# A two-layer interaction network on eight cores: tile 0's split units as float32 matmuls on the raw weights, more gathers ahead, fewer later

## The chip, the cores and the metric

The kernel runs on all 8 cores of one Trainium2 chip, each core with its own eighth of the batch and no exchange between cores. The metric is the device time of the slowest core in microseconds (us).

## What is computed

The inputs are 1024 samples with 32 table indices each, 32 embedding tables of 64 columns, 16 dense values a sample and the weights. The reference, cut to what matters:

```python
e = stack([tbl_f[ids[:, f]] for f in range(32)], axis=1)          # (1024, 32, 64)
# layer i of two: hidden is e in the first, 64 rows of y0 in the second
z = einsum('bhd,bfd->bhfd', hidden, x).reshape(B, H * 32, 64)      # all products of rows
y = relu(einsum('bcd,oc->bod', z, w_i) + b_i)                      # 128 outputs
hidden, direct = y[:, :64], y[:, 64:]                              # last layer: all direct
h = concat([direct0.sum(-1), y1.sum(-1), dense_ctx], axis=1)       # 64 + 128 + 16
out = relu(relu(h @ W_top1 + b_top1) @ W_top2 + b_top2) @ W_top3
```

## The kernel before, in words

Each core has 128 samples, worked on in 16 tiles of 8 samples, so that a tile has 8 x 64 = 512 columns. For every tile the program does the following; all of it is written out by hand as one instruction list for each engine, with semaphores between them, so the order in the code is the order in which an engine works.

- **Gather.** GpSimd (POOL) fetches the embedding rows with 32 indirect DMAs (`gather(n)`, L315 to L320), two for a tile. The row numbers are the ids plus the start of each table, added once by POOL (L307 to L313). 14 gathers are issued first (`FIRST_GATHERS`), then POOL waits until tiles 0 and 1 have been spread (L364), then come 10 more up to `EARLY_GATHERS` = 24, and the last 8 are laid between POOL's other work of the tiles 1 to 6 (`gather_late`, `LATE`).
- **Spread.** SyncE (SP) writes each tile's rows to memory (`write_x`, L293) and loads them back in rotated order into `xrot` (`load_x`, L267) and `xoth` (`load_other`, L298). Tiles 0 and 1 are spread by TensorE instead (`spread_x`, L838).
- **First layer.** VectorE (DVE) makes the products `z0` for the next tile (`products0`, L653), TensorE (PE) multiplies them in float32 (`layer0(t+1)`, L772, four matmuls on L784), and a last small matmul adds 16 pairs that stand alone: from `za_early` (tiles 0 and 1, L787), from `za` (tiles 2 and 3, made by POOL in `products_alone_late`, L329), or from a stack in `zps` for the later ones (L796). A stack is made for a set of three tile pairs: POOL multiplies (`products_set`) and later subtracts (`low_set`), ScalarE (ACT) rounds between the two, and SP copies it into place in `stack_pair(n)` (L395), once per pair of tiles.
- **Second layer.** Its products fall into a plain half unit, which is multiplied as float32 (`layer1_plain`), a mixed half unit, and three split units i = 0, 1, 2 of four 128 x 512 blocks each. A split unit of tile t goes through four steps: DVE multiplies `z` (`products1(i, t)`, L698), ACT rounds it to float32r in `zh` (`round1`, L526), PE multiplies `zh` with the high and the low part of the weights (`layer1_high`, eight float32r matmuls, L828), POOL subtracts `zl = z - zh` (`low1`, L326), and PE multiplies `zl` with the high part (`layer1_low`, four matmuls, L834). For unit 1 (`FIRST`) of tiles 0 and 15 and for unit 2 of tile 15 DVE does the subtraction (L704).
- **Weights.** The second layer's raw weights `w1s` are loaded into the memory of `z[:, 2]`; ACT and DVE make the high and low parts `w1h` and `w1l` from them before tile 0's unit 2 is written there.

The order of tile 0 and tile 1 on PE, around which the change is made:

```python
layer1_high(FIRST, 0); layer1_high(0, 0); mixed_lows(0); layer1_low(FIRST, 0); layer1_high(2, 0)
for t in range(1, TILES):
    layer0(t + 1)
    if t == 1: layer1_low(0, 0)
    layer1_plain(t); layer1_low(2, t - 1); layer1_high(0, t); layer1_high(1, t)
    layer1_low(0, t); mixed_highs(t); layer1_high(2, t); mixed_lows(t); layer1_low(1, t)
```

At the end come three small dense layers (L896 to L917).

## Time and profile before

| | us |
|---|---|
| median of 3 runs | 290.36 (290.13 to 292.15) |
| time of the profiled execution | 286.21 |
| its span on the slowest core, core 5 | 284.4 (cores 281.3 to 284.4) |
| busy in the span: PE / POOL / DVE / ACT | 271.4 / 245.4 / 232.5 / 206.8 |

The span runs from the first to the last instruction of a core. The profiled execution took 286.21 us, 1.8 us more than the span of its slowest core, and 4.15 us less than the median of the runs without a profile. A busy PE is one with a matmul under way; the waits of each engine are read from the timeline and the chain of waits.

### The profile page before, as it was taken

To read this page: it belongs to the slowest core of one execution; us is meant where nothing else is said; L and a number is where in the kernel's file an instruction comes from. 1 tells how busy PE (TensorE), PEld (TensorE's weight loads), DVE (VectorE), ACT (ScalarE), POOL (GpSimd) and SP (SyncE) were. 2 spreads that over 40 slices of the span, in tenths; PEclk is the share of its full clock that TensorE was granted. 3 is DMA by queue.
4 is the path that set the end of the run, shared out by engine and by line. 5 is a ranking of instruction groups with operands and counts; after the bars stand their busy time and mean duration, and the time that the engine had idled before them with its cause. 6 is when DMAs were issued, how large, how long until landed. Compare 5 with 4: busy or idle time off the path is not lost.

```text
span 284.4 us, 3096 instructions; the slowest of 8 cores (281.3 to 284.4 us)
## 1 busy us (share of the span) xinstructions
PE 271.4 (95%) x958; PEld 176.9 (62%) x958; DVE 232.5 (82%) x167; ACT 206.8 (73%) x229; POOL 245.4 (86%) x87
## 2 busy tenths in 40 slices
PE   5998988999999999999999999999999999999995
PEld 2432455574857567675748576767667685858774
DVE  2176897998784999998979979499999999979731
ACT  2065759796786679896959878957989989898503
POOL 5780789899999999999999999989999999999400
PEclk9999997999999999999999999999999999999999
DMA  5699999899029999894954933999999792000000
GB/s 118 111 239 242 218 217 254 197 211 207 9 55 205 248 259 286 219 191 90 220 105 96 211 75 71 212 224 215 238 221 221 187 219 76 2 0 0 0 0 0
DMA packets 22385, 43.88 MB, mean 154 GB/s; under 512 B 13601, under 2 KB 14130, under 8 KB 18530
## 3 DMA queue, kind: packets, MB, share of 16 engines
q1 hardware_dynamic: 20162, 40.54, 63.4%
q10 hardware_dynamic: 1184, 2.10, 2.9%
q0 software_dynamic: 1024, 1.05, 2.2%
q8 instruction: 7, 0.11, 0.2%
q14 instruction: 8, 0.07, 0.1%
HBM read 40.27 MB, written 2.10 MB: 149 GB/s over the span
## 4 chain that ended last, share of the span: by engine, by line
PE 57%; POOL 18%; issue 17%; ACT 6%; DVE 1%; another core or an unknown queue 1%; POOLq 0%; ACTq 0%
PE y L828 18%; POOL zl L326 14%; PE y L784 11%; PE y L834 10%; PE y L808 6%; PE y L855 3%; PE y L815 3%; POOL rows L317 3%; PE y L821 1%; ACT topA L509 1%; ACT zh L526 1%; ACT xrot L548 1%; PE y L848 1%; PE y L796 1%
## 5 line engine op out<-in xcount | busy, mean ns | idle before, releaser
L326 POOL TENSOR_TENSOR zl<-z,zh 128x2048 fp32r<-128x2048 f32 x45 | 205.6, 4603 | 3.5 <-ACT zh L526 2.0
L526 ACT ACTIVATE zh<-z 128x2048 fp32r<-128x2048 f32 x48 | 91.8, 1913 | 36.5 <-DVE z L698 31.9
L698 DVE TENSOR_TENSOR z<-topA,xrot 128x2048 f32<-128x2048 f32 x48 | 109.6, 2285 | 10.5 <-POOL zl L326 7.2
L828 PE MATMUL y<-zh,w1h 128*128 128x512 f32 x192 | 75.6, 394 | 2.3 <-ACT zh L526 2.0
L828 PE MATMUL y<-zh,w1l 128*128 128x512 f32 x192 | 75.4, 393 | 0.0
L509 ACT ACTIVATE topA<-y,cols 32x512 f32<-32x512 f32 (+1 forms) x96 | 62.2, 648 | 5.1 <-remote 2.6
L834 PE MATMUL y<-zl,w1h 128*128 128x512 f32 x192 | 58.3, 426 | 2.3 <-POOL zl L326 2.3
L784 PE MATMUL y<-z,w 128*128 128x512 f32 x128 | 58.6, 601 | 0.3 <-issue 0.3
L834 PEld LDWEIGHTS y<-zl,w1h 128*128 128x128 f32 x192 | 35.6, 188 | 18.1 <-issue 7.9
L317 POOL DMA_INDIRECT rows<-in_table,table_rows x32 | 33.3, 1040 | 14.6 <-issue 7.4
L828 PEld LDWEIGHTS y<-zh,w1h 128*128 128x128 f32 x192 | 36.2, 189 | 11.1 <-ACT zh L526 2.4
L784 PEld LDWEIGHTS y<-z,w 128*128 128x128 f32 x128 | 24.5, 193 | 27.0 <-issue 25.9
L828 PEld LDWEIGHTS y<-zh,w1l 128*128 128x128 f32 x192 | 36.3, 189 | 7.6
L659 DVE TENSOR_TENSOR z<-other,xrot 128x2048 f32<-128x2048 f32 x14 | 31.9, 2281 | 8.4 <-issue 4.4
L808 PE MATMUL y<-zp,w1p 128*128 128x512 f32 x64 | 30.3, 595 | 0.0
L679 DVE TENSOR_TENSOR zp<-topA,xrot 128x1024 f32<-128x1024 f32 x16 | 19.4, 1214 | 2.7 <-ACT topA L509 2.7
L808 PEld LDWEIGHTS y<-zp,w1p 128*128 128x128 f32 x64 | 12.0, 190 | 12.6 <-issue 11.7
L685 DVE TENSOR_TENSOR topA<-topA,xrot 128x1024 f32<-128x1024 f32 x16 | 19.5, 1221 | 0.0
L692 DVE TENSOR_TENSOR zml<-topA,zmh 128x1024 fp32r<-128x1024 f32 x16 | 19.4, 1213 | 0.0
L519 ACT ACTIVATE y<-y,cols 128x512 f32<-128x512 f32 x16 | 10.6, 662 | 10.2 <-PE y L834 9.8
L715 DVE TENSOR_REDUCE sum_high<-y 128x8 f32<-128x512 f32 x16 | 11.0, 690 | 6.9 <-ACT y L519 6.9
L533 ACT ACTIVATE zmh<-topA 128x1024 fp32r<-128x1024 f32 x16 | 16.1, 1008 | 0.1
(70 smaller groups left out, 178.0 us busy)
## 6 DMA issues: line engine op xcount, KB each, us to landing
xrot<-x_rows SPq DMA_DIRECT2D x120, 256.0 KB, 6.9
xoth<-x_rows SPq DMA_DIRECT2D x56, 64.0 KB, 6.8
x_rows<-rows SPq DMA_DIRECT2D x32, 64.0 KB, 7.2
zps<-zqh SPq DMA_DIRECT2D x12, 64.0 KB, 2.0
z<-in_w ACTq DMA_DIRECT2D x1, 640.0 KB
rows<-in_table,table_rows POOLq DMA_INDIRECT x32, 8.3
...
```

The source lines that it names most:

```text
L317: pool.indirect_dma_start(out=rows[:, t, g, :], out_offset=None, in_=table, in_offset=bass.IndirectOffsetOnAxis(ap=table_rows[:, n:n + 1], ...
L326: nc.gpsimd.tensor_tensor(zl[:, i, :, :], z[:, i, :, :], zh[:, i, :, :].bitcast(F32), ALU.subtract).then_inc(z_low[i], 1)
L509: nc.scalar.activation(left[dst:dst + n, i, :], first_layer(t)[DIRECT + h:DIRECT + h + n, :], ACT.Relu, bias=bias0[DIRECT + h:DIRECT + h + ...
L526: nc.scalar.activation(zh[:, i, :, :], z[:, i, :, :], ACT.Copy).then_inc(z_high[i], 1)
L659: nc.vector.tensor_tensor(z0[:], view(other[:], 0, [[0, UNIT], [1, N]]), xrot[:, s, 0:UNIT, :], ALU.mult).then_inc(z0_made, UNIT)
L679: nc.vector.tensor_tensor(zp[:], hidden[:, 0:PLAINS, :], x[:, 0:PLAINS, :], ALU.mult).then_inc(plain_made, 1)
L685: nc.vector.tensor_tensor(zm, hidden[:, PLAINS:UNIT, :], x[:, PLAINS:UNIT, :], ALU.mult).then_inc(mixed_made, 1)
L698: nc.vector.tensor_tensor(z[:, i, :, :], hidden, x, ALU.mult).then_inc(z_made[i], 1)
L784: nc.tensor.matmul(y, w0[:, j, :], z0[:, j, :], start=(j == 0), stop=False)
L808: mm = nc.tensor.matmul(y1[:, t % 2, :], w1p[:, j, :], zp[:, j, :], start=(j == 0), stop=False)
L828: mm = nc.tensor.matmul(y1[:, t % 2, :], w[:, i, j, :], zh[:, i, j, :], start=False, stop=False)
L834: mm = nc.tensor.matmul(y1[:, t % 2, :], w1h[:, i, j, :], zl[:, i, j, :], start=False, stop=(i == NSPLIT - 1 and j == UNIT - 1))
```

## The change

- `layer1_first` is new: the three split units of tile 0 are no longer rounded and subtracted. Each is four float32 matmuls of the raw product with the raw weights `w1s`. So tile 0 has no `round1`, no `low1`, no `layer1_high` and no `layer1_low`, and all `z_high`, `z_low` and `low_done` counts start one tile later.
- The raw weights lie in `z[:, 2]` and must stay until tile 0 is done, so unit 2 of tile 0 is written into `z[:, 1]` once PE has multiplied unit 1 from there (`z_first`, and the new waits on `high_done` in `products1`).
- On PE tile 0 becomes: mixed highs, unit 1, unit 0, mixed lows, unit 2. `layer1_low(0, 0)` and `layer1_low(2, 0)` of the tile 1 stretch are gone.
- 28 gathers come early instead of 24, so four stand between POOL's other work instead of eight.
- DVE adds the row numbers between its second and its third memset, in place of POOL.
- On ACT `place_other(2)` comes ahead of tile 1's outputs with no `round1` before it.
- On SP `stack_pair(n)` moves from the start of an iteration to behind `load_x(u, [0])`.

```diff
--- before.py
+++ after.py
@@ -59,12 +59,12 @@
 PAIR_ROWS = HALF * PAIR_TILES
 STACK = 3 * PAIR_ROWS
 FIRST_GATHERS = 14
-EARLY_GATHERS = 24
+EARLY_GATHERS = 28
 EARLY_WRITES = 6
 SET_WRITES = 10
 WRITE_AHEAD = 8
 
-LATE = (0, 1, 2, 3, 4, 6, 8)
+LATE = (0, 1, 2, 3, 4)
 WARM = 7
 KIND_ALONE = UNIT
 KIND_STACK = UNIT + 1
@@ -135,6 +135,10 @@
         w1s = flat[:, 2, 0:NSPLIT * UNIT * OUT].rearrange("p (i j o) -> p i j o", i=NSPLIT, j=UNIT)
...
+        z_first = [z[:, 0, :, :], z[:, 1, :, :], z[:, 1, :, :]]
 
 
@@ -304,12 +308,6 @@
         @block.gpsimd
         def _(pool):
 
-            pool.wait_ge(ids_in, 16)
-            nc.gpsimd.tensor_tensor(
-                table_rows[:].rearrange("p (t g) -> p t g", g=GATHERS),
-                id_base[:, 0:GATHERS * TILES].rearrange("p (t g) -> p t g", g=GATHERS),
-                view(id_base[:], GATHERS * TILES, [[0, TILES], [1, GATHERS]]),
-                ALU.add).then_inc(rows_known, 1)
             pool.wait_ge(rows_known, 1)
 
             def gather(n):
@@ -321,8 +319,8 @@
 
             def low1(i, t):
 
-                pool.wait_ge(z_high[i], t + 1)
-                at_least(pool, low_done[i], t)
+                pool.wait_ge(z_high[i], t)
+                at_least(pool, low_done[i], t - 1)
                 nc.gpsimd.tensor_tensor(zl[:, i, :, :], z[:, i, :, :], zh[:, i, :, :].bitcast(F32),
                                         ALU.subtract).then_inc(z_low[i], 1)
 
@@ -365,9 +363,7 @@
             for n in range(FIRST_GATHERS, EARLY_GATHERS):
                 gather(n)
 
-            low1(0, 0)
             products_alone_late()
-            low1(2, 0)
             for t in range(1, TILES):
                 low1(0, t)
                 if t in SET_AT:
@@ -442,7 +438,8 @@
                     for copy in range(2):
                         write_x(sp, t + WRITE_AHEAD, copy)
                 n = t // PAIR_TILES + 1
-                if t % PAIR_TILES == 0 and ALONE <= PAIR_TILES * n < TILES:
+                stacked = t % PAIR_TILES == 0 and ALONE <= PAIR_TILES * n < TILES
+                if stacked and t + X_SLOTS >= TILES:
                     stack_pair(n)
                 if t + X_SLOTS < TILES:
                     u = t + X_SLOTS
@@ -464,6 +461,8 @@
                     sp.wait_ge(mixed_made, t + 1)
                     sp.wait_ge(z_made[1], t + 1)
                     load_x(sp, u, [0])
+                    if stacked:
+                        stack_pair(n)
                     if t == 0:
                         for w in range(EARLY_WRITES, SET_WRITES):
                             sp.wait_ge(gathered[w], 16 * GATHERS)
@@ -515,14 +514,17 @@
                                      bias=bias0[0:DIRECT, :]).then_inc(direct_relu, 1)
 
             def last_out(t):
-                act.wait_ge(low_done[NSPLIT - 1], t + 1)
+                if t:
+                    act.wait_ge(low_done[NSPLIT - 1], t)
+                else:
+                    act.wait_ge(high_done[NSPLIT - 1], 1)
                 nc.scalar.activation(y1[:, t % 2, :], y1[:, t % 2, :], ACT.Relu, bias=bias1).then_inc(last_relu, 1)
 
             def round1(i, t):
 
                 act.wait_ge(z_made[i], t + 1)
-                at_least(act, high_done[i], t)
-                at_least(act, z_low[i], t)
+                act.wait_ge(high_done[i], t)
+                at_least(act, z_low[i], t - 1)
                 nc.scalar.activation(zh[:, i, :, :], z[:, i, :, :], ACT.Copy).then_inc(z_high[i], 1)
 
             def round_mixed(t):
@@ -587,10 +589,8 @@
             act.wait_ge(x_copied, UNIT * SPREAD)
             hidden_out(0, 1)
             round_mixed(0)
-            round1(FIRST, 0)
-            round1(0, 0)
+            act.wait_ge(alone_made, SPREAD)
             place_other(2)
-            round1(2, 0)
             hidden_out(1, 0)
             direct_out(1)
             hidden_out(1, 1)
@@ -694,13 +694,18 @@
             def products1(i, t):
 
                 hidden, x = operands(SPLIT[i], t)
-                at_least(dve, z_low[i], t)
-                nc.vector.tensor_tensor(z[:, i, :, :], hidden, x, ALU.mult).then_inc(z_made[i], 1)
+                if t == 0 and i == 2:
+                    dve.wait_ge(high_done[FIRST], 1)
+                if t == 1:
+                    for m in ((0,), (2,), range(NSPLIT))[i]:
+                        dve.wait_ge(high_done[m], 1)
+                at_least(dve, z_low[i], t - 1)
+                nc.vector.tensor_tensor(z[:, i, :, :] if t else z_first[i], hidden, x, ALU.mult).then_inc(z_made[i], 1)
 
             def low1(i, t):
 
-                dve.wait_ge(z_high[i], t + 1)
-                at_least(dve, low_done[i], t)
+                dve.wait_ge(z_high[i], t)
+                at_least(dve, low_done[i], t - 1)
                 nc.vector.tensor_tensor(zl[:, i, :, :], z[:, i, :, :], zh[:, i, :, :].bitcast(F32),
                                         ALU.subtract).then_inc(z_low[i], 1)
 
@@ -718,6 +723,12 @@
 
             nc.vector.memset(turns[:], 0.0).then_inc(zeros_made, 1)
             nc.vector.memset(x32, 0.0).then_inc(zeros_made, 1)
+            dve.wait_ge(ids_in, 16)
+            nc.vector.tensor_tensor(
+                table_rows[:].rearrange("p (t g) -> p t g", g=GATHERS),
+                id_base[:, 0:GATHERS * TILES].rearrange("p (t g) -> p t g", g=GATHERS),
+                view(id_base[:], GATHERS * TILES, [[0, TILES], [1, GATHERS]]),
+                ALU.add).then_inc(rows_known, 1)
             nc.vector.memset(zq[:], 0.0).then_inc(zeros_made, 1)
             dve.wait_ge(w0_in, 16)
             nc.vector.tensor_tensor(w0[:, 0:FIRST_KINDS, :], w0_ab[:, 0, :, :], w0_ab[:, 1, :, :], ALU.add).then_inc(w0_folded, 1)
@@ -741,7 +752,6 @@
             products1(FIRST, 0)
             products1(0, 0)
             low_mixed(0)
-            low1(FIRST, 0)
             dve.wait_ge(w1_low, 2)
             products1(2, 0)
             for t in range(1, TILES):
@@ -821,15 +831,22 @@
                     mm = nc.tensor.matmul(y1[:, t % 2, :], w1mh[:, j, :], zml[:, j, :], start=False, stop=False)
                 mm.then_inc(mixed_low_done, 1)
 
+            def layer1_first(i):
+                pe.wait_ge(z_made[i], 1)
+                for j in range(UNIT):
+                    mm = nc.tensor.matmul(y1[:, 0, :], w1s[:, i, j, :], z_first[i][:, j, :], start=False,
+                                          stop=(i == NSPLIT - 1 and j == UNIT - 1))
+                mm.then_inc(high_done[i], 1)
+
             def layer1_high(i, t):
-                pe.wait_ge(z_high[i], t + 1)
+                pe.wait_ge(z_high[i], t)
                 for j in range(UNIT):
                     for w in (w1h, w1l):
                         mm = nc.tensor.matmul(y1[:, t % 2, :], w[:, i, j, :], zh[:, i, j, :], start=False, stop=False)
                 mm.then_inc(high_done[i], 1)
 
             def layer1_low(i, t):
-                pe.wait_ge(z_low[i], t + 1)
+                pe.wait_ge(z_low[i], t)
                 for j in range(UNIT):
                     mm = nc.tensor.matmul(y1[:, t % 2, :], w1h[:, i, j, :], zl[:, i, j, :], start=False,
                                           stop=(i == NSPLIT - 1 and j == UNIT - 1))
@@ -863,22 +880,19 @@
             layer0(1)
             pe.wait_ge(w1m_low, 1)
             mixed_highs(0)
-            pe.wait_ge(w1_low, 1)
-            layer1_high(FIRST, 0)
+            layer1_first(FIRST)
+            layer1_first(0)
+            mixed_lows(0)
+            layer1_first(2)
             pe.wait_ge(w1_low, 2)
-            layer1_high(0, 0)
-            mixed_lows(0)
-            layer1_low(FIRST, 0)
-            layer1_high(2, 0)
             for t in range(1, TILES):
                 if t + 1 == ALONE:
                     pe.wait_ge(wp_low, 1)
                 if t + 1 < TILES:
                     layer0(t + 1)
-                if t == 1:
-                    layer1_low(0, 0)
                 layer1_plain(t)
-                layer1_low(2, t - 1)
+                if t > 1:
+                    layer1_low(2, t - 1)
                 layer1_high(0, t)
                 layer1_high(1, t)
                 layer1_low(0, t)
```

PE, from the mixed highs of tile 0 to the start of tile 2's first layer. Before (L815 mixed highs, L828 highs, L821 mixed lows, L834 lows, L784 first layer; each L828 pair stands eight times in a row where the dots are):

```order
L815 MATMUL y<-zmh,w1mh 128x512
L815 MATMUL y<-zmh,w1ml 128x512
L828 MATMUL y<-zh,w1h 128x512
L828 MATMUL y<-zh,w1l 128x512
...
L821 MATMUL y<-zml,w1mh 128x512 x2
L834 MATMUL y<-zl,w1h 128x512 x4
L828 MATMUL y<-zh,w1h 128x512
...
L784 MATMUL y<-z,w 128x512 x4
L791 MATMUL y<-za,w 128x512
L834 MATMUL y<-zl,w1h 128x512 x4
L808 MATMUL y<-zp,w1p 128x512 x2
L834 MATMUL y<-zl,w1h 128x512 x4
```

And now, where L837 is the new `layer1_first` and the other lines have moved by ten or so:

```order
L825 MATMUL y<-zmh,w1mh 128x512
L825 MATMUL y<-zmh,w1ml 128x512
L837 MATMUL y<-z 128x512 x8
L831 MATMUL y<-zml,w1mh 128x512 x2
L837 MATMUL y<-z 128x512 x4
L794 MATMUL y<-z,w 128x512 x4
L801 MATMUL y<-za,w 128x512
L818 MATMUL y<-zp,w1p 128x512 x2
```

Twelve float32 matmuls stand where 24 highs and 12 lows of the split units stood, the last eight of those lows on both sides of L808.

POOL, from its first instruction of the program's own to the middle of tile 2. Before:

```order
L308 ISA
L308 TENSOR_TENSOR table_rows<-id_base 128x32
L317 DMA rows<-in_table,table_rows 128x64 x24
L326 TENSOR_TENSOR zl<-z,zh 128x2048
L334 TENSOR_TENSOR za<-xlow,xhigh 64x512
L326 TENSOR_TENSOR zl<-z,zh 128x2048 x2
L317 DMA rows<-in_table,table_rows 128x64
L326 TENSOR_TENSOR zl<-z,zh 128x2048 x3
L343 TENSOR_TENSOR zq<-xlow,xhigh 96x512
```

And now:

```order
L315 DMA rows<-in_table,table_rows 128x64 x28
L332 ISA
L332 TENSOR_TENSOR za<-xlow,xhigh 64x512
L324 TENSOR_TENSOR zl<-z,zh 128x2048
L315 DMA rows<-in_table,table_rows 128x64
L324 TENSOR_TENSOR zl<-z,zh 128x2048 x3
L341 TENSOR_TENSOR zq<-xlow,xhigh 96x512
```

Two subtractions of tile 0 and the add are gone, four gathers have come forward, and the row `ISA`, which the compiler sets ahead of POOL's first arithmetic instruction (it names the routine library that the engine uses), has moved from the start of the program to behind the 28th gather.

## Rows read from the trace of the kernel before

**Rows 1.** Chain in order of time, core 5: start us, us, what.
```profile
138.15 4.62 POOL zl L326
...
144.00 3.43 PE y L784 x8
...
158.94 3.43 PE y L784 x8
...
162.61 1.72 PE y L808 x4
164.33 0.92 PE y L834 x4
165.25 3.64 PE y L828 x16
```

**Rows 2.** Timeline, POOL from 28 us: start, us, engine, line, what [idle before].
```profile
28.33 0.94 POOL L317 DMA_INDIRECT rows<-in_table,table_rows  x1 [6.88 <-ACT xrot L548]
...
41.61 4.57 POOL L326 TENSOR_TENSOR zl<-z,zh 128x2048 fp32r<-128x2048 f32 x1
46.12 1.28 POOL L334 TENSOR_TENSOR za<-xlow,xhigh 64x512 f32<-64x512 f32 x1
53.27 4.61 POOL L326 TENSOR_TENSOR zl<-z,zh 128x2048 fp32r<-128x2048 f32 x1 [1.37 <-PE y L834]
59.03 13.67 POOL L326 TENSOR_TENSOR zl<-z,zh 128x2048 fp32r<-128x2048 f32 x3
72.67 1.28 POOL L343 TENSOR_TENSOR zq<-xlow,xhigh 96x512 f32<-96x512 f32 x1
74.11 0.98 POOL L317 DMA_INDIRECT rows<-in_table,table_rows  x1 [0.16 <-issue]
...
79.68 1.30 POOL L353 TENSOR_TENSOR zql<-zq,zqh 96x512 fp32r<-96x512 f32 x1
```

**Rows 3.** Timeline, PE of tiles 0 to 3.
```profile
30.16 3.60 PE L784 MATMUL y<-z,w 128*128 128x512 f32 x8
34.74 0.50 PE L815 MATMUL y<-zmh,w1mh 128*128 128x512 f32 x1
43.77 0.50 PE L828 MATMUL y<-zh,w1h 128*128 128x512 f32 x1 [1.99 <-ACT zh L526]
46.48 4.47 PE L784 MATMUL y<-z,w 128*128 128x512 f32 x8
64.73 3.60 PE L784 MATMUL y<-z,w 128*128 128x512 f32 x8
69.31 1.99 PE L808 MATMUL y<-zp,w1p 128*128 128x512 f32 x4
84.32 0.50 PE L796 MATMUL y<-zps,wp 96*128 96x512 f32 x1
```

**Rows 4.** Timeline, DVE and ACT of tiles 0 and 1.
```profile
31.75 4.49 DVE L698 TENSOR_TENSOR z<-topA,xrot 128x2048 f32<-128x2048 f32 x2 [1.01 <-ACT topA L509]
...
45.77 0.68 DVE L709 TENSOR_REDUCE sum_low<-y 64x8 f32<-64x512 f32 x1 [1.81 <-ACT y L514]
46.38 2.27 DVE L698 TENSOR_TENSOR z<-topA,xrot 128x2048 f32<-128x2048 f32 x1
48.69 1.91 ACT L526 ACTIVATE zh<-z 128x2048 fp32r<-128x2048 f32 x1 [0.26 <-DVE z L698]
```

**Rows 5.** Timeline, the first us.
```profile
2.64 0.24 POOL L308 TENSOR_TENSOR table_rows<-id_base 128x32 int32<-128x32 int32 x1 [2.20 <-DMA id_base<-in_ids]
3.34 8.21 PE L855 MATMUL y<-zq 128*128 128x512 f32 x14 [3.34 <-DVE zq L721]
```

**Rows 6.** Page, part 6: the gathers, the last figure us to landing.
```profile
rows<-in_table,table_rows POOLq DMA_INDIRECT x32, 8.3
```

**Rows 7.** Windows, core 5: from:to, us, PE busy, granted clock, DMA share, GB/s.
```profile
46.00:48.00 2.00, 2.00 (x4) 0.50 1.04 241
```

**Rows 8.** The view of the cores: span, mean granted clock.
```profile
core 0: 282.6 us, clock 1.000
```

## The prediction

> **What bounds the kernel now.** The page's first part, in the table above, has PE busy for 271.4 us and POOL for 245.4 of 284.4, and such averages over stages cannot say which of the two sets the time. The chain in order of time decides it. The last stretch in which it runs through POOL's subtractions is the one at 138.15 us; from 144.00 us, where PE starts the first layer of tile 8 (it works one tile ahead), it runs on PE alone to the last tile. There the next tile starts at 158.94, so a PE-bound tile lasts 14.94 us [rows 1]. The end, 284.4 us, is therefore 140.4 us after PE's start on tile 8. I call that start T8, and likewise T2 to T7; a change gains what T8 gains, as nothing behind it is touched.
>
> The timeline then shows why T8 is late. T2 is 46.48 and T3 is 64.73 [rows 3]; with T8 at 144.00 the six tiles took 97.5 us, where six times 14.94 is 89.6. POOL is the reason. It starts tile 1's first subtraction at 53.27 after its only wait there, 1.37 us, and from then on it works without a gap: three subtractions take 13.67, a gather among them adds 0.98 + 0.16, and tile 2's set adds 1.28 + 1.30 [rows 2]. That is 14.8 us for a tile with one gather and 17.4 for tile 2. In front of that, POOL spent 41.61 to 51.9 on tile 0's two subtractions and on `za`. PE itself waited 1.99 us for ACT's rounding in tile 0 [rows 3], and thereafter this core's granted clock was 0.50 at 46 to 48 us, the 1.2 GHz level [rows 7].
>
> **The change, part by part.** Core 5 is used throughout; times are from its span's start.
>
> *PE, tile 0.* A float32 unit costs what four float32 matmuls cost in the first layer, 3.43 us. A split unit costs half of the sixteen highs, 1.82, plus 0.92 for its lows, 2.74 [rows 1]. The float32 form is 0.7 us dearer, 2.1 us for three units. But it waits for a product alone, not for a rounding or a subtraction. PE starts the mixed highs at 34.74 [rows 3]; four of them at 3.64/16 are 0.9 us, so 35.65. Unit 1's and unit 0's products end at 31.75 + 4.49 = 36.24 [rows 4], unit 1's about half-way, so neither is late. Unit 1 to 39.1, unit 0 to 42.5, mixed lows 0.46 to 43.0. Unit 2's product now waits until PE has finished with unit 1: 39.3 + 2.27 = 41.6, 1.4 us ahead of need. Queued behind it on DVE are tile 2's `z0` and tile 1's products; they can begin at 41.6, as DVE's own subtraction is gone. Unit 2 ends at 46.5; 0.2 us for the changes between matmul kinds makes T2 = 46.7, as good as the old 46.48. The gain isn't here.
>
> *PE, tile 1.* Two groups of lows, 2 x 0.92, leave this stretch. A tile with a `za` matmul has 69.31 - 64.73 = 4.58 us from its start to the plain half unit, the others 162.61 - 158.94 = 3.67 [rows 1, 3], so tiles 2 and 3 cost 0.91 more than 14.94. Tile 1's stretch drops the lows of unit 2 of the tile before it, so it takes 14.94 + 0.91 - 0.91. If nothing waits: T3 = 61.6, T4 = 77.5, then 14.94 each, T8 = 137.3.
>
> *POOL.* The ten gathers from 28.33 took until 41.61, the usual spacing being 1.2 us. Four more end at 46.5, `za` takes 1.28, so POOL is free at 47.8 [rows 2]. PE asks for `za` at 46.7 + 3.5 = 50.2, so that is covered. The first subtraction of tile 1 waits for ACT. DVE makes its product after unit 2 (41.6), `z0` (of a product's form, 2.3) and a sum of 0.68, which itself waited 1.81 us for ACT before: 44.6 to 46.9, where it was 46.38 to 48.65; the rounding takes 1.91 [rows 4]. ACT is free for it, as three roundings went. So POOL starts at 48.8 instead of 53.27. From there, by the durations above: tile 2 at 63.7, tile 3 at 81.1, tile 4 at 95.9, then one more gather at tile 4, then 13.67 a tile, less than PE's 14.94.
>
> *Does POOL keep up?* PE needs unit 1's lows 0.91 us before the next T, and unit 0's at 3.67 + 1.72 + 0.92 + 3.64 = 9.95 behind a T [rows 1]. Tile 2's unit 1 is ready at 63.7 + 4.57 + 1.28 + 1.14 + 4.57 = 75.3, needed at 76.6. Tile 3's is ready at 81.1 + 4.57 + 1.14 + 4.57 = 91.4, needed at T5 - 0.91 = 91.5. It just holds, and from tile 5 on POOL gains 1.3 us a tile. The late gathers are four in place of eight, worth 4 x 1.14 to POOL; without that tiles 5 to 7 would not hold. I charge 0.1 us for near misses.
>
> *SP.* `stack_pair` used to stand in front of the loads and held them until the set's subtraction ended at 79.68 + 1.30 = 80.98; PE had its stack at 84.32, 3.34 us later [rows 2, 3]. Now the loads go first and the stack waits behind `load_x`, whose condition, DVE's product of unit 1, is met some 10 us before the set is ready. The set ends at 75.3 + 1.3 = 76.6, the stack is there at 79.9, and PE asks at T4 + 3.43 = 80.9. Cost nothing; if four loads of the queue stood in its way, about 2 us, once. The loads come earlier, and no step of the sum is paid for by that.
>
> *DVE's add.* POOL's took 0.24 us, and PE's first matmuls wait for DVE's third memset at 3.34 [rows 5]. A DVE form isn't in the trace; between nothing and 0.5 us. The memset moves by as much, and PE runs from there without a gap to 11.5. I take 0.2. The gathers start when they did.
>
> *The row `ISA`.* It used to fall in POOL's wait for the ids, which lasted 2.20 us [rows 5], so it cost at most 2.2, behind cover. Now it stands between the 28th gather and `za`. Between 0 and 2.2 us; POOL has 1.0 us to spare before 48.8, so the sum bears 0 to 1.2. Subtractions follow gathers in the old trace without any gap (41.61) [rows 2]; I take it as short, and 0.
>
> *Sum.* T8 goes from 144.00 to 137.3 + 0.1 + 0.2 = 137.6: 6.4 us less, 284.4 to 278.0 for the span, 286.21 to 279.8 for a profiled execution. The runs without a profile are 4.15 us above the profiled one; I carry the difference over as it is: 290.36 - 6.4 = 284.0 us.
>
> **The rivals.** A measurement of this kernel can tell about 1%, 2.9 us, from no change.
>
> *A routine load behind the gathers.* POOL stands still between the 28th gather and `za` for longer than it did at the start: more than the 2.2 us that were under cover there [rows 5], up to 8.3 us, which is what a transfer takes to land in this kernel [rows 6]. In the middle, 5.3 us, `za` ends at 46.5 + 5.3 + 1.3 = 53.1. PE stops in tile 2's first layer from 50.2 on, and POOL starts tile 1 4.3 us later than forecast, which passes on in full to T8, since tile 3 has no slack: 284.0 + 4.3 = 288.3 us. For it: the row moved there, to a time of full DMA queues. Against: at its old place it took less than 2.2. The Trainium skill (GPSIMD Engine Reference, Instruction dispatch) says that the first call to a freshly loaded kernel pays a load of its code of about 6 us that no profile instruction shows; by that figure, as an estimate, this case would be 289.0 us. The trace speaks against the figure for this row, since 6 us would not have fitted ahead of POOL's first arithmetic at 2.64 us [rows 5].
>
> *Tile 1 is supplied no sooner.* If the product of tile 1 starts at 46.38 as before, because of `high_done` or of an output of ACT in front of it, POOL starts at 50.6, 1.8 later. Gain 4.6: 285.8 us. A clock drop elsewhere ends near here too: at 0.50 the eight L784 rows took 4.47 instead of 3.60 [rows 3], and a drop twice that long costs 1.7: 285.7 us. Against: PE has no wait left in tile 0, and core 0, whose mean clock is 1.000 [rows 8], ran through the same program without a drop.
>
> *Slower.* The same row, if it first had to wait for the last gathers to land, 8.3 us [rows 6], and then fetched code through the same busy DMA engines for another 8.3: 16.6 us. POOL would start tile 1 at 46.5 + 16.6 + 1.3 = 64.4, 15.6 late, T8 = 153.2, 9.2 us slower: 299.6 us. It decides from the point where POOL is 6.4 late, that is a standstill of 7.4 us. For it: DMA share 1.04 at that time [rows 7]. Against: the old position showed next to nothing.
>
> *The change doesn't relieve POOL.* The four gathers that come forward cost 4 x 1.2 = 4.8, and the two subtractions that go 2 x 4.57 = 9.1, so 4.3 us remain, and the wait of 1.37 with it. This rival needs gathers twice as long, and has next to no chance of its own.
>
> **How the numbers follow.** Forecast, with its near misses, 284.0: 0.66. Tile 1 supplied no sooner or a clock drop, 285.8: 0.18. Routine load, 288.3: 0.10. Slower by the long standstill: 0.05. The last 0.01 is for what I don't see. Faster by over 1% means below 287.5: the first two cases nearly whole, 0.83. Within 1%: the load, and its shorter forms, 0.12. Slower: 0.05. The range: downwards PE's own limit, no charges at all, and the runs without a profile losing more to POOL than the profiled one did, 2 us below the forecast, 282.0; upwards the second case with the full 1.2 us of the `ISA` row on top, and a little of the load case, 287.6. The likeliest case alone is 282.5 to 285.3.
>
> **What would show it.** Right: T2 near 46.7 to 47.0, no wait of PE over 0.3 us between 31 us and the tail, granted clock 1.0 from 8 us on, POOL's first subtraction at 48.8 to 49.2, T3 near 61.7 and T8 near 137.6, a PE-bound tile still 14.94. Wrong: POOL idle for microseconds ahead of `za`; PE waiting on `zl` in tiles 3 and 4; tile 0's units longer than 3.43; the stack late for tile 4; or T8 where forecast and the time not moved, which would put the limit behind it.

## The result, and the profile after the change

The changed kernel is slower. Its median is 294.67 us (290.31 to 338.34, 22 runs) against 292.41 us (285.34 to 306.29, 22 runs) of the kernel before beside it, 0.8% more; the ratio is 1.0192, with a 95% interval from 1.0144 to 1.0241. The forecast was 284.0 us. Medians here and below are over all executions, while ratios leave out those with one die over 1% longer at a lower clock, or over 1.5% above the fastest: that removes pairs of cores at a clock of 0.8 to 0.9 throughout, but also many executions of the kernel before with the standstill told of below.

The view of the cores of the changed kernel shows that it has two results, not one (by the view's numbering, cores 0 to 3 are one die of the chip and 4 to 7 the other):

```profile
core 0: 275.6 us, clock 1.000
...
core 2: 277.0 us, clock 1.000
...
core 4: 280.8 us, clock 1.000
core 5: 289.8 us, clock 0.976
...
core 7: 291.3 us, clock 0.977
```

Before, all eight cores lay between 281.3 and 284.4 us. Core 0 is 7.0 us faster than its 282.6 [rows 8]; cores 5 and 7 are 5 to 7 us slower than they were and set the time. I call cores 4 to 7 the disturbed die, and 5 and 7 its odd cores. On the other chips used below it was sometimes the cores 0 to 3, so it is a place, not a number. The profiled execution is no outlier: in the others core 5 was at 288.5 us or more each time. Three times I use, as in the prediction, T1, T2 and T3: PE's starts on the first layer of tiles 1, 2 and 3; T0 is that of tile 0.

Core 0 did what the prediction drew up. Its timeline (start, us, engine, line, operation, [idle before]; PE, with one row of DVE):

```profile
34.17 7.03 PE L837 MATMUL y<-z 128*128 128x512 f32 x16
...
41.50 3.59 PE L837 MATMUL y<-z 128*128 128x512 f32 x8
44.94 3.60 PE L794 MATMUL y<-z,w 128*128 128x512 f32 x8
...
60.00 2.31 PE L794 MATMUL y<-z,w 128*128 128x512 f32 x5
```

```profile
37.90 2.29 DVE L703 TENSOR_TENSOR z<-topA,xrot 128x2048 f32<-128x2048 f32 x1 [2.14 <-PE y L837]
```

T2 to T3 is 15.06 us and PE has no gap there. DVE's product of unit 2 starts 3.73 us after PE's start on unit 1; a unit takes 3.44 us there, so nearly at once when unit 1 is through. Now core 5, PE (L867 is the last part of tile 0's spread, L794 with L797 the first layer, L837 the float32 units):

```profile
16.78 1.04 PE L867 MATMUL y<-zps,turns 128*32 128x512 f32 x2
17.75 2.84 PE L794 MATMUL y<-z,w 128*128 128x512 f32 x6
22.82 2.03 PE L794 MATMUL y<-z,w 128*128 128x512 f32 x2 [2.22 <-issue]
25.00 2.07 PE L797 MATMUL y<-za_early,w 16*128 16x512 f32 x2 [0.16 <-DVE za_early L643]
...
37.32 3.60 PE L794 MATMUL y<-z,w 128*128 128x512 f32 x8
...
42.93 7.03 PE L837 MATMUL y<-z 128*128 128x512 f32 x16
49.39 1.02 PE L831 MATMUL y<-zml,w1mh 128*128 128x512 f32 x2
54.12 5.12 PE L837 MATMUL y<-z 128*128 128x512 f32 x8 [3.71 <-issue]
59.09 3.17 PE L794 MATMUL y<-z,w 128*128 128x512 f32 x7
```

Two standstills, and behind each a stretch at a granted clock of 0.50, the 1.2 GHz level: from 24 to 32 us (L797 takes 2.07 us, on core 0 1.12) and from 54 to 56 us (unit 2 takes 5.12, on core 0 3.59). The first puts tile 1's first layer at 37.32, where it was 30.16 [rows 3]; the second puts T2 at 59.09, forecast 46.7. The chain of core 5 shows that nothing was lost or gained behind that:

```profile
59.25 3.43 PE y L794 x8
74.29 3.43 PE y L794 x8
...
149.99 3.43 PE y L794 x8
164.92 3.43 PE y L794 x8
```

A PE-bound tile is still 14.93, as in [rows 1]; T8 is 150.0, and T2 to T8 took 90.7 us, forecast 90.6. The whole miss of this core, 12.4 us, lies ahead of T2: 7.2 us up to T1 and 5.2 from there to T2. Not all of the 7.2 is the first standstill. In the kernel before core 5 began tile 0's first layer here:

```profile
16.75 3.70 PE L784 MATMUL y<-z,w 128*128 128x512 f32 x8
```

Now it is 17.75, so 1.0 us was lost earlier; this start lies anywhere between 16.4 and 18.7 us on the eight cores, on the die without standstills too. T0 to T1 grew from 13.4 to 19.6 us, and 6.2 us are the standstill's.

What was waited for? First ACT, on core 5, while PE spreads tile 0:

```profile
15.17 0.60 ACT L550 ACTIVATE xrot<-y 128x512 f32<-128x512 f32 x1 [0.26 <-issue]
17.05 0.60 ACT L550 ACTIVATE xrot<-topA 128x512 f32<-128x512 f32 x1 [1.29 <-issue]
21.44 0.60 ACT L550 ACTIVATE xrot<-topA 128x512 f32<-128x512 f32 x1 [3.79 <-remote]
23.65 0.59 ACT L555 ACTIVATE xt<-y 32x512 f32<-32x512 f32 x1 [1.61 <-remote]
```

PE had ended the matmuls for `xt` (L867) at 16.78 + 1.04 = 17.82; ACT copied them 5.8 us later. On core 0 the same copy starts 0.04 us after PE's end, 15.39 + 1.04:

```profile
15.39 1.04 PE L867 MATMUL y<-zps,turns 128*32 128x512 f32 x2
```

```profile
16.47 0.59 ACT L555 ACTIVATE xt<-y 32x512 f32<-32x512 f32 x1 [0.38 <-PE y L867]
```

"issue" and "remote" say that the record of the semaphore is missing, not that nothing was waited for. The second place, DVE and POOL of core 5:

```profile
51.78 2.29 DVE L703 TENSOR_TENSOR z<-topA,xrot 128x2048 f32<-128x2048 f32 x1 [7.25 <-issue]
```

```profile
35.50 0.94 POOL L315 DMA_INDIRECT rows<-in_table,table_rows  x1 [15.54 <-ACT xrot L550]
...
51.27 0.94 POOL L315 DMA_INDIRECT rows<-in_table,table_rows  x1 [0.27 <-issue]
52.32 1.28 POOL L332 TENSOR_TENSOR za<-xlow,xhigh 64x512 f32<-64x512 f32 x1
61.07 4.55 POOL L324 TENSOR_TENSOR zl<-z,zh 128x2048 fp32r<-128x2048 f32 x1 [7.47 <-ACT zh L528]
```

DVE's product of unit 2 waits for `high_done[FIRST]`. By core 0's 3.73 us it was due at 42.93 + 3.73 = 46.66; it started at 51.78, 5.1 us late. The even cores of the disturbed die have a third, smaller form. Core 4, DVE's first product of tile 1, which waits for `high_done[0]`:

```profile
48.15 2.29 DVE L703 TENSOR_TENSOR z<-topA,xrot 128x2048 f32<-128x2048 f32 x1 [3.45 <-remote]
```

There T3 is 63.91 behind a T2 of 46.30, 17.6 us in place of 15.06. PE began units 1 and 0 at 35.54 and was through with them 6.9 us later, at 42.4; ACT's outputs of tile 1 had ended by 44.7 us.

In all these places an engine waits for a semaphore of PE, and each falls into a row of gathers on POOL, or just behind it (19.0 us was the last start of the first row on core 5, 51.3 of the second). The kernel before has both rows of gathers too, and its profiled execution has a trace of it. ACT's first activation of tile 0's first layer, core 5:

```profile
23.45 0.65 ACT L509 ACTIVATE topA<-y,cols 64x512 f32<-64x512 f32 x1 [2.63 <-remote]
```

On core 0 the same wait is 0.78 us, to 22.34, and from the first layer of tile 0 to that of tile 1 cores 0 to 3 took 12.2 us, cores 4 to 7 12.9 to 13.6. The Trainium skill (Perfetto Trace Analysis, Tensor Engine Instruction) says that the end the profiler gives a matmul is computed, and that its semaphore is pushed only when the write is acknowledged and is seen by others later still, outside the profiled piece. That leaves room for a PE row that ends at 17.82 with its reader at 23.65; how long it takes is measured here, 0.04 us on core 0 and 5.8 us on core 5.

### The profile page after: what moved, and what is told of

It reads as the page before. It is cut to its first block, busy times and chain, and to the rows that moved or that the text cites. A ratio compares the mean times of both kernels' runs of the same rounds, so it can differ in the third digit from the quotient of the medians.

```text
span 291.3 us, 3063 instructions; the slowest of 8 cores (275.6 to 291.3 us)
## 1 busy us (share of the span) xinstructions
PE 276.4 (95%) x946; PEld 176.4 (61%) x946; DVE 230.4 (79%) x167; ACT 201.8 (69%) x226; POOL 233.4 (80%) x84
## 4 chain that ended last, share of the span: by engine, by line
PE 88%; issue 3%; another core or an unknown queue 2%; ACT 2%; DMA 1%; DVE 1%; ACTq 1%; POOL 0%
PE y L845 28%; PE y L794 18%; PE y L851 14%; PE y L818 10%; PE y L825 5%; PE y L837 5%; PE y L831 2%; ACT xrot L550 1%; DMA rows<-in_table,table_rows 1%; PE y L797 1%; PE y L806 1%; PE y L801 1%; PE other L861 1%; PE y L865 1%
## 5 line engine op out<-in xcount | busy, mean ns | idle before, releaser
L324 POOL TENSOR_TENSOR zl<-z,zh 128x2048 fp32r<-128x2048 f32 x43 | 196.6, 4599 | 11.7 <-ACT zh L528 7.4
L528 ACT ACTIVATE zh<-z 128x2048 fp32r<-128x2048 f32 x45 | 86.2, 1915 | 31.4 <-DVE z L703 31.3
L845 PE MATMUL y<-zh,w1h 128*128 128x512 f32 x180 | 70.5, 392 | 0.0
L845 PE MATMUL y<-zh,w1l 128*128 128x512 f32 x180 | 70.1, 390 | 0.0
L794 PE MATMUL y<-z,w 128*128 128x512 f32 x128 | 58.4, 596 | 4.4 <-DVE z L651 3.2
L851 PE MATMUL y<-zl,w1h 128*128 128x512 f32 x180 | 53.9, 422 | 0.0
L315 POOL DMA_INDIRECT rows<-in_table,table_rows x32 | 30.5, 952 | 26.1 <-ACT xrot L550 15.9
L794 PEld LDWEIGHTS y<-z,w 128*128 128x128 f32 x128 | 24.0, 189 | 30.9 <-issue 25.8
L845 PEld LDWEIGHTS y<-zh,w1l 128*128 128x128 f32 x180 | 33.8, 188 | 7.4 <-issue 0.2
L845 PEld LDWEIGHTS y<-zh,w1h 128*128 128x128 f32 x180 | 33.8, 188 | 7.4 <-issue 0.2
L818 PEld LDWEIGHTS y<-zp,w1p 128*128 128x128 f32 x64 | 11.9, 189 | 13.5 <-issue 12.9
L679 DVE TENSOR_TENSOR zp<-topA,xrot 128x1024 f32<-128x1024 f32 x16 | 19.4, 1210 | 0.4 <-ACT topA L508 0.4
L651 DVE TENSOR_TENSOR z<-other,xrot 128x512 f32<-128x512 f32 x8 | 5.5, 692 | 15.2 <-issue 10.0
L837 PE MATMUL y<-z 128*128 128x512 f32 x24 | 13.4, 718 | 3.4 <-issue 3.4
```

The lines of the kernel that those rows point to most:

```text
L315: pool.indirect_dma_start(out=rows[:, t, g, :], out_offset=None, in_=table, in_offset=bass.IndirectOffsetOnAxis(ap=table_rows[:, n:n + 1], ...
L324: nc.gpsimd.tensor_tensor(zl[:, i, :, :], z[:, i, :, :], zh[:, i, :, :].bitcast(F32), ALU.subtract).then_inc(z_low[i], 1)
L528: nc.scalar.activation(zh[:, i, :, :], z[:, i, :, :], ACT.Copy).then_inc(z_high[i], 1)
L794: nc.tensor.matmul(y, w0[:, j, :], z0[:, j, :], start=(j == 0), stop=False)
L818: mm = nc.tensor.matmul(y1[:, t % 2, :], w1p[:, j, :], zp[:, j, :], start=(j == 0), stop=False)
L837: mm = nc.tensor.matmul(y1[:, 0, :], w1s[:, i, j, :], z_first[i][:, j, :], start=False, stop=(i == NSPLIT - 1 and j == UNIT - 1))
```

## The experiments

Theory A: on one die PE's semaphores come microseconds late, and the change put hand-overs from PE to DVE on the path. Rivals: B, the start of the program costs it; C, the four additional gathers; D, SP's loads, which come earlier. After the first four runs, theory F: it is a long row of gathers that holds PE's semaphores back. The first row is the fourteen gathers ahead of POOL's pause, the second row those behind it. T0 to T3 are read in the profiled execution; spans are given for each core's median over the executions, where not said otherwise. The runs were on four chips: e1 to e4 on one, e5 to e8, e9 to e15, and e16 with e17.

**e1: unit 2 in memory of its own.**
```diff
-        z_first = [z[:, 0, :, :], z[:, 1, :, :], z[:, 1, :, :]]
+        z_last = [turns[:, 0:4, :].rearrange("p k o -> p (k o)"), hA[:, :, :].rearrange("p m s -> p (m s)"), zq[:], z[:, 2, 3, :]]
...
                 if t == 0 and i == 2:
-                    dve.wait_ge(high_done[FIRST], 1)
+                    for j in range(UNIT):
+                        mult = nc.vector.tensor_tensor(z_last[j], hidden[:, j, :], x[:, j, :], ALU.mult)
...
                 if t == 1:
-                    for m in ((0,), (2,), range(NSPLIT))[i]:
-                        dve.wait_ge(high_done[m], 1)
+                    dve.wait_ge(high_done[i], 1)
```


> The changed kernel, but tile 0's third product is written to four free pieces of memory (four quarter products), so that VectorE no longer waits for TensorE to finish with unit 1; tile 1's products still wait for the matmuls that read their own buffer. Theory A (on cores 4 to 7 TensorE's semaphores reach VectorE and ScalarE microseconds late while the DMA queues are full, and the change put two such hand-overs on the path): the 7 us standstill of VectorE in front of unit 2 on cores 5 and 7 is gone, T2 there falls from 59 to 60 to some 52 to 54, cores 0 to 3 stay at 276 to 277, the slowest core falls by 4 to 6 us to about 287 (without profile), ratio to the kernel before 0.98 to 1.00. Theory B (something at the start of the program costs it all): cores 5 and 7 stay near 290.

290.81 us, ratio 1.016 (1.0015 to 1.0305). T2 - T1 is 16.4 us on all eight cores, the odd ones of the disturbed die too (0 to 3 here), so the second standstill is gone. But the next hand-over took its place; core 3, DVE's first product of tile 1:

```profile
54.38 2.29 DVE L706 TENSOR_TENSOR z<-topA,xrot 128x2048 f32<-128x2048 f32 x1 [6.34 <-remote]
```

T3 - T2 is 17.3 to 18.2 on that die, and T1 is 36.4 and 35.7 on its odd cores. Theory A holds for the place; B holds for a part as well, since 288.1 and 289.0 us remain there. The gain expected was 4 to 6 us, to about 287 us; that did not come.

**e2 to e4: one part undone each.** e2 lets POOL add the row numbers, e3 has 24 early gathers and eight late ones, e4 issues the stack ahead of the loads. The edit of e3:
```diff
-EARLY_GATHERS = 28
+EARLY_GATHERS = 24
...
-LATE = (0, 1, 2, 3, 4)
+LATE = (0, 1, 2, 3, 4, 6, 8)
```


> The changed kernel with the row numbers added by GpSimd again, as before. Theory B (VectorE's addition, or the gathers' time relative to the rest, brings the standstill at 15 to 24 us on cores 5 and 7): the first layer of tile 1 starts at 30 to 31 us on every core, the slowest core gains 4 to 7 us, ratio about 0.985 to 1.00. Theory A: nothing changes by more than 1 us, cores 5 and 7 remain the last, ratio 1.01 to 1.02.

> The changed kernel with 24 early gathers and eight late ones, as before. Theory C (four more early gathers make the transfers, and with them the semaphores of cores 4 to 7, late): the standstills of cores 5 and 7 become as short as before the change, the slowest core gains 4 us or more. Theory A: the standstills at unit 2 stay (they come from the added hand-over), the slowest core stays within 2 us; cores 0 to 3, which have no standstill, lose 1 to 4 us to GpSimd in tiles 3 to 7 (278 to 281 instead of 276 to 277).

> The changed kernel with the stack of a pair issued ahead of the loads in SyncE's queue, as before. By Theory A this has no part in the loss: ratio 1.01 to 1.02, cores 5 and 7 last; the one core that waited 2.5 us for the stack at tile 4 (core 3) does so no longer. If the earlier loads of the changed kernel are what fills the DMA queues (Theory D), the standstills of cores 5 and 7 shorten and the slowest core gains 3 us or more.

291.41, 293.20 and 292.79 us; ratios 1.0118 (0.9921 to 1.0314), 1.02 (0.99 to 1.0499) and 1.0197 (1.0072 to 1.0322). None undoes the loss: C, as the whole of it, falls with e3 and D with e4. e3 costs the quiet die about 2 us (278.3 to 278.9), as expected, and it holds the hint that led on: its second row has ten gathers, PE's gap at unit 2 is at most 2.1 us there (on odd cores 4.4 and 6.5 in e2, 1.4 and 7.9 in e4), and T3 - T2 is 15.0 to 15.1 on all cores. e2 has one odd core with T1 at 29.92, one with 35.24.

**e5: unit 0 ahead of unit 1,** on top of e1, on PE as shown and on DVE likewise.
```diff
-            layer1_first(FIRST)
             layer1_first(0)
+            layer1_first(FIRST)
```


> The kernel with unit 2 in four free pieces, and besides tile 0 takes unit 0 ahead of unit 1, so that tile 1's first product waits for matmuls that end 3.4 us earlier. Theory A (late semaphores of TensorE on one die): the first product of tile 1 is no longer held, T3 - T2 is 15.1 to 16 us on all cores (it was 17.3 to 18.2 on the disturbed die's cores), even cores of that die 278 to 279, odd ones 285 to 288 with their standstill at 15 to 24 us unchanged. If the hold at tile 1 has another cause, T3 - T2 stays at 17.3 or more.

Half of what was expected came. The even cores' T3 - T2 is 15.0 and 15.1 (278.5 us at most), the odd ones' still 18.0 and 18.1: on core 3 the product waits from 44.5 to 52.3 us, though PE began unit 0 at 39.23 and was through with it 3.44 us later, at 42.7. 290.92 us. This hand-over is 9.6 us late where core 4's above was 5.7 late: it is not a fixed time, and 3.4 us more slack were not enough.

**e6: the kernel before, again.**

> The kernel before itself, for the spans of its eight cores in several executions. Theory A and F (a state of one die that both kernels meet): in about half of the executions an odd core of that die is at 289 to 292 against 282 to 284 elsewhere, with TensorE's first layer of tile 1 starting at 35 to 38 us in place of 30. Theory B (the change brings the standstill at 15 to 24 us): no execution of this kernel has it, all cores 281 to 285.

Its executions, and those of the kernel before beside e5 to e8, have odd cores of that die between 282 and 291 us: 290.5 in one, 284.2 and 285.6 in another. The profiled one has T1 at 29.9 on both, so no trace of the kernel before shows the long form. The expectation of 35 to 38 us was met on one core of e16 (37.7, the other 32.9), which is that kernel with one part of the change.

**e7: eight gathers before the pause, and e8: the second row later.** e7 is the first edit below, with `EARLY_GATHERS` = 22 and `LATE` = (0, 2, 3, 4, 6, 8, 10) besides; e8 is the edit behind the dots, and nothing else.
```diff
-FIRST_GATHERS = 14
+FIRST_GATHERS = 8
...
-            pool.wait_ge(x_copied, UNIT * SPREAD)
+            pool.wait_ge(high_done[FIRST], 1)
```


> The changed kernel with 8 gathers before the pause in place of 14, 14 after it, and ten late ones. Theory F (TensorE's semaphores arrive late on one die while GpSimd's gathers are being issued and for 3 to 4 us after the last of them: 22.8 and 23.6 us where the last was issued at 19 to 20, 51.8 where it was at 51.3): the standstill at 15 to 24 us goes, the first layer of tile 1 starts at 29 to 31 us on all cores, also the odd ones; the standstill at unit 2 stays, as 14 gathers still run there. Rival (the transfers as a whole, or the instruction streams, hold the semaphores): the odd cores still start tile 1 at 35 to 37. The time is also raised by six more late gathers, 1.1 us each on GpSimd, so cores 0 to 7 of the undisturbed die at 279 to 283.

> The changed kernel with its second fourteen gathers started only when TensorE has finished unit 1. Theory F: no gather runs when unit 1's semaphore is sent, so VectorE is held in front of unit 2 by no more than 0.5 us on every core, T2 - T1 is 16.4; but unit 0's semaphore is then sent among gathers, and on the disturbed die tile 1's first product starts 3 us or more after it. GpSimd comes free at 56 to 57 us in place of 47, so T3 is some 8 us later everywhere and the time about 8 to 10 us longer. Rival (transfers in general): T2 - T1 stays at 20 us or more on the odd cores of the disturbed die.

Each removes the standstill whose gathers it takes away, and leaves the other. Core 3 of e7, PE and DVE:

```profile
29.42 3.17 PE L794 MATMUL y<-z,w 128*128 128x512 f32 x7
...
50.48 6.42 PE L837 MATMUL y<-z 128*128 128x512 f32 x8 [7.96 <-DVE z L703]
```

```profile
48.13 2.29 DVE L703 TENSOR_TENSOR z<-topA,xrot 128x2048 f32<-128x2048 f32 x1 [11.49 <-remote]
```

T1 is 28.9 to 30.2 on all cores. PE was through with unit 1 at 35.03 + 3.73 = 38.76, so DVE got the semaphore 9.4 us late. On the other odd core, 1, PE's gap at unit 2 was only 1.3 us: the size varies. Core 3 of e8, PE and DVE:

```profile
38.51 3.60 PE L794 MATMUL y<-z,w 128*128 128x512 f32 x8
...
44.12 7.03 PE L837 MATMUL y<-z 128*128 128x512 f32 x16
...
54.88 3.60 PE L794 MATMUL y<-z,w 128*128 128x512 f32 x8
```

```profile
47.85 2.29 DVE L703 TENSOR_TENSOR z<-topA,xrot 128x2048 f32<-128x2048 f32 x1 [2.13 <-PE y L837]
```

Here the product starts 3.73 us after unit 1's start, to the hundredth as on core 0 above, while the first row's standstill is still there. T2 - T1 is 16.4 us on all eight cores. What I expected of tile 1 in e8, 3 us or more, did not come: DVE ran on to tile 1's product, at 52.86 us on core 3, without a wait; four gathers of the row had been issued by then. The times, 303.63 and 299.02 us, are those of kernels with other costs (late gathers; `za` 8 us late) and say nothing on F.

**e9 and e10: all gathers in groups;** e10 with e1's memory, e5's order and e4's queue as well, and its last group waits for `high_done[0]`.
```diff
-            for n in range(FIRST_GATHERS):
-                gather(n)
-            pool.wait_ge(x_copied, UNIT * SPREAD)
-            for n in range(FIRST_GATHERS, EARLY_GATHERS):
+            for n in range(EARLY_GATHERS):
+                if n == 8:
+                    pool.wait_ge(t_copied, 1)
+                if n == FIRST_GATHERS:
+                    pool.wait_ge(x_copied, UNIT * SPREAD)
+                if n == FIRST_GATHERS + 8:
+                    pool.wait_ge(high_done[FIRST], 1)
                 gather(n)
```


> The changed kernel with its 28 early gathers in groups of 8, 6, 8 and 6, each group after the first behind a semaphore that comes some microseconds after the group before (turned copy of tile 0, the copies of tile 1, TensorE's end with unit 1). Theory F (a long row of gathers holds TensorE's semaphores back on one die, from about the ninth gather on and until 3 to 4 us after the last): both standstills go or shrink below 1.5 us, the odd cores of that die start tile 1 at 29 to 31 us and T2 is 46 to 48, the slowest core is at 279 to 283 and the ratio to the kernel before 0.97 to 0.985 by the fast runs. GpSimd comes free at 48 to 49 us in place of 46 to 47: cores of the undisturbed die 277 to 278. Rival (the number of gathers before a hand-over doesn't matter, only that some are in flight): standstills as in the changed kernel, odd cores at 288 or more.

> The groups of gathers together with unit 2's product in free memory, unit 0 ahead of unit 1, and the stack issued ahead of the loads. Theory F with A: what is left of late semaphores has more slack, so no core has T2 - T1 over 16.6 or T3 - T2 over 15.8, all eight cores within 276 to 280, ratio 0.965 to 0.98. Rival: if the odd cores still stand still at 15 to 24 us, they are at 284 or more as in the run with unit 0 first.

279.79 us (279.63 to 280.82), ratio 0.9737 (0.9643 to 0.9832), and 279.77 us, 0.9719 (0.9627 to 0.9811). Both beat both kernels, and every core of e9 is between 276.2 and 279.0 us in every execution. T0 to T1 is 12.2 us, T2 - T1 16.4 and T3 - T2 15.0 to 15.1 on all eight cores of both. So gathers under way do no harm as such: PE's hand-overs of tiles 0 and 1 fall among the groups here and are on time, but for 0.6 us at unit 2 on the odd cores. e10's further edits bring nothing on top. Core 5 of e9, PE and DVE:

```profile
29.27 3.60 PE L797 MATMUL y<-z,w 128*128 128x512 f32 x8
...
34.88 7.03 PE L840 MATMUL y<-z 128*128 128x512 f32 x16
...
45.63 3.60 PE L797 MATMUL y<-z,w 128*128 128x512 f32 x8
```

```profile
39.22 2.29 DVE L706 TENSOR_TENSOR z<-topA,xrot 128x2048 f32<-128x2048 f32 x1 [2.74 <-PE y L840]
```

**e11: the cause doubled.** All 28 early gathers in one row: the wait for `x_copied` is left out.

> The changed kernel with all 28 early gathers in one row, without the pause after the fourteenth, to about 37 us. Theory F: on the disturbed die every semaphore of TensorE from 15 us to 40 us is late, the first layer of tile 1 starts at 40 us or later on the odd cores and at 33 or later on the even ones; unit 2's and tile 1's hand-overs after 41 us are on time on cores that are not later than that. Rival (transfers in general): the standstill at 15 to 24 us keeps its length, 5 to 8 us on odd cores.

302.71 us. T1 is 50.1, 53.5, 43.0 and 53.2 us on cores 4 to 7, and 28.4 to 29.8 on cores 0 to 3, which end at 275.6 to 276.9 us in the profiled execution: on the quiet die 28 gathers in a row cost nothing. Core 5, PE, ACT and POOL:

```profile
27.19 2.07 PE L796 MATMUL y<-za_early,w 16*128 16x512 f32 x2 [4.68 <-issue]
```

```profile
44.15 1.33 ACT L507 ACTIVATE topA<-y,cols 64x512 f32<-64x512 f32 x2 [14.35 <-remote]
```

```profile
36.99 0.95 POOL L315 DMA_INDIRECT rows<-in_table,table_rows  x1 [0.27 <-issue]
```

ACT waits there for `l0_done` of matmuls that PE ended at 27.19 + 2.07 = 29.26; it comes 14.9 us late, 7.2 after the start of the last gather. The expectation was 40 us or later for the odd cores and 33 or later for the even ones.

**e12: the changed kernel again,** beside e9 to e11.

> The changed kernel itself, on this chip beside the others. By every theory as before: cores of the undisturbed die 276 to 278, even cores of the other one 280 to 281, its odd cores 285 to 292, ratio 1.01 to 1.03.

294.16 us; 276.5 to 278.0 on the quiet die, 280.9 on the even, 290.6 and 291.9 on the odd cores: as the first time.

**e13 to e15: each row by itself, and the size of a group.** e13 is the kernel before with its first fourteen as 8 and 6; e14 the changed kernel with only its second fourteen grouped; e15 is e9 with `n == 11` for `n == 8`.

> The kernel before with its first fourteen gathers as 8 and 6, the second group behind the turned copy of tile 0; nothing else. Theory F: its odd cores lose their standstill at 15 to 24 us as well, no execution has a core above 285, the median falls to 285 to 286.5 and the executions agree within 1 us apart from clock drops of whole pairs of cores. Then the change's own gain, with the standstills gone in both, is 286 - 279.8 = 6 us. Rival (the kernel before is not held by gathers): odd cores at 288 to 292 in a third or more of the executions.

> The changed kernel with only the second fourteen gathers in groups (8, and 6 behind TensorE's end with unit 1). Theory F: the standstill at 15 to 24 us stays, odd cores of the disturbed die start tile 1 at 35 to 38, but the standstill at unit 2 shrinks below 1.5 us (T2 - T1 at most 18 there) and T3 - T2 is 15.1 to 16 on all cores; odd cores at 283 to 286, time 286 to 289. Rival (the second standstill follows from the first): T2 - T1 stays at 20 or more.

> The kernel with all gathers in groups, its first group of 11 in place of 8 (then 3, 8 and 6). Theory F with a number that matters: hand-overs of TensorE from 14 us on are late by 1 to 3 us on the odd cores of the disturbed die, the first layer of tile 1 starts there at 30.5 to 34, time 281 to 285. If only gathers in flight count, whatever their number, it is as with the group of 8: 279.8.

e13: 285.97 us beside 290.62 of the kernel before; 285.05 without the three executions that have pairs of cores at 0.9 or 0.8. The ratio, 0.996 (0.9897 to 1.0023), says no difference, but by what it leaves out it can't see a standstill that comes in a part of the executions. The cores can: apart from those pairs none is above 285.4, where the kernel before beside it has a core of the disturbed die at 288.5 to 291.9 in six of eighteen. (I had expected 285 at most, and executions within 1 us; they are within 2.6.) So the kernel before pays the first standstill too, in part of its executions.

The runs on this one chip, by their odd cores 5 and 7:

| run | gathers, first and second row | T1 | T2 - T1 | T3 - T2 | median, us |
|---|---|---|---|---|---|
| e11 | 28 in one row | 53.5, 53.2 | 16.4, 16.4 | 15.0, 15.1 | 302.71 |
| e12, the changed kernel | 14; 14 | 37.9, 38.7 | 23.2, 20.1 | 15.1, 15.0 | 294.16 |
| e14 | 14; 8 and 6 | 35.3, 37.9 | 16.4, 16.4 | 15.0, 15.1 | 286.84 |
| e15 | 11 and 3; 8 and 6 | 33.1, 29.8 | 16.4, 16.4 | 15.1, 15.1 | 281.42 |
| e9 | 8 and 6; 8 and 6 | 29.3, 29.3 | 16.4, 16.4 | 15.1, 15.1 | 279.79 |

Each standstill goes with its own row, whatever becomes of the other, and is worth about 7 us. In e15 T0 to T1 is 16.2 and 13.3 us on the odd cores, where it is 12.2 in e9: three more gathers in the group bring a part of the standstill back. Whether their number counts or how late the group ends is not told apart, and the times themselves overlap (279.82 to 282.75 against 279.63 to 280.82).

**e16 and e17: who adds the row numbers.** e16 is the kernel before with DVE's addition and nothing else; e17 is e14 with POOL's addition.

> The kernel before with one part of the change alone: VectorE adds the row numbers. Theory G (this part makes the standstill at 15 to 24 us regular: the changed kernel had it in all its executions, the kernel before in about half): an odd core of the disturbed die is at 289 or more in nearly every execution, median 290 to 293. Rival (the part has no effect): the odd cores spread as those of the kernel before, from 283 to 292, same median within 1 us.

> The changed kernel with its second fourteen gathers in groups, as in e14, and GpSimd adding the row numbers again. Theory G: in half of its executions or more the odd cores of the disturbed die are free of the standstill at 15 to 24 us, at 277 to 281, where e14 had one at 283.5 or more in all ten; median 281 to 285. Rival (the addition's engine has no effect): odd cores at 283 to 286 in nearly every execution, median 286 to 287.

e16: 292.87 us, ratio 1.0141 (1.0036 to 1.0245). The medians (292.43 before) don't tell it from the rival, as the expectation had asked. By its other count, an odd core at 289 us or more, it is six of six executions against seven of eleven of the kernel before beside it, which is weak. Stronger is a count that I made only afterwards: both odd cores (but for pairs at 0.9) are at 287.1 us or more in six of six against four of eleven. Core 1, PE:

```profile
25.55 3.63 PE L784 MATMUL y<-z,w 128*128 128x512 f32 x4 [3.13 <-DVE z L645]
```

e17: 280.01 us, ratio 0.9717 (0.9602 to 0.9831). In four of six executions the odd cores are at 277.8 to 278.3 us, in two one of them is at 283.9 and 284.6; in e14 one was at 283.8 to 286.0 in each of ten, on another chip. The profiled executions of all runs with a first row of 14 say it more clearly. T0 to T1 on the odd cores of the disturbed die is 12.7 to 13.6 us on seven of eight cores where POOL adds (before, e2, e6, e17; the eighth 17.7), and 16.3 us or more on 17 of 18 where DVE adds (the changed kernel, e1, e3, e4, e5, e8, e12, e14, e16; the other 12.7). On each of three chips both kinds were run. So DVE's addition goes with the first standstill and makes it nearly regular; why is not known.

## Why the prediction was wrong

The likeliest case, 284.0 us, and the range of 282.0 to 287.6 were wrong, and the change went the other way: 1.9% slower in place of 2.2% faster.

- **The step that failed** is PE's tile 0: "Unit 2's product now waits until PE has finished with unit 1 [...] 1.4 us ahead of need". The sum took the semaphore to arrive when PE's row ends. On cores 0 to 3 it does; on core 5 of the disturbed die it took 5.1 us more, 3.7 beyond the slack, and a stretch at half clock made it 5.2 at T2. The same step let tile 1's products begin at once in the sum; their new wait for `high_done[0]` was worth 2.6 and 2.4 us on the even cores there. e8, e9 and e14 show it by taking away the gathers and not the wait.
- **DVE's add** was charged 0.2 us for its duration. By itself that is high for seven cores (PE's first matmul at 3.38 to 3.43, before 3.34); on core 1, where the addition waited for the ids, it is 4.41. Its real price is that the first standstill, which the kernel before has in a part of its executions, comes in nearly all: 6.2 us on core 5. I looked at who waits for the addition and not at what else it moves.
- **The carry.** "The runs without a profile are 4.15 us above the profiled one; I carry the difference over as it is." It was no overhead: in e9 the profiled execution is at 279.72 and the others at 279.63 to 280.82. The three timed runs at 290.13 to 292.15 have what e6's and e16's odd cores show, a standstill that the profiled one nearly lacked; as their cores' spans were not recorded, this is argued from the other executions. The profiled execution was at 286.21, forecast to fall to 279.8; that e9, with the standstills out, is at 279.79 is in part luck, as the next point shows. The late row at 23.45 above was there to be read; I had looked at core 5 by its gaps in tile 0 and after.
- **The rest of the sum** held behind T2: T2 to T3 15.0 (14.9), T2 to T8 90.7 (90.6), a float32 unit 3.44 (3.43; 44.94 - 41.50 on core 0). POOL started tile 1 at 47.20 on core 0, whose first layer of tile 1 began 1.6 us ahead of core 5's: 48.8 less 1.6. But with the standstills out of both, 285.05 (e13 without its pairs) to 279.79 us (e9) is 5.3 us, and I had summed up 6.4. T2 "as good as the old 46.48" compared it with a core that had lost time: a late hand-over at 23.45, and the half clock of [rows 7]. From e13 to e9 T2 - T1 grows from 15.6 to 16.4 us, where the sum had 0.2 more, and T3 - T2 falls from 17.7 to 15.1, by 2.6, where the sum had 3.4.
- **SP's stack** was to cost nothing, with 2 us if loads stood in its way. On core 3 PE waited 2.49 us for it in the first layer of tile 4:

```profile
82.61 0.77 PE L806 MATMUL y<-zps,wp 96*128 96x512 f32 x1 [2.49 <-DMA zps<-zql]
```

The stretch from T4 to T5 took 19.4 us there in place of 14.9. It did not set the end, as cores 5 and 7 were later. In e9 PE waited 1.7 and 1.2 us for it on cores 0 and 6, and these two end last, at 277.9 and 277.8 us against 276.9 and less: once the standstills are gone, this term is worth about 1 us in such an execution.
- **The row `ISA`** cost nothing, as taken: `za` starts at 52.32 behind a gather that ends at 52.21. The load of about 6 us by the Trainium skill (GPSIMD Engine Reference, Instruction dispatch) was not met at this place.
- **The rivals.** "Tile 1 is supplied no sooner" named `high_done` as one cause, and something like it is what the even cores of the disturbed die had: their first product came at 48.15 us on core 4 (the rival said 46.38) and they ended at 280.8 and 280.4 us, 2.4 to 2.8 above the 278.0 forecast for the span, where the rival had 1.8. But they did not set the time. A clock drop elsewhere came too, as a consequence of the standstills. The case that ended slower placed the cause in POOL; it was in the hand-overs. None of the rivals had a semaphore that comes late. On core 0 the drop of [rows 7] did not come: its granted clock is 1.00 from 14 to 62 us.
